# Orthogonal filter: adjoint chunks among the update slots, made in quarters of two PSUM banks each

## The edit

`make` of an H chunk among the update slots was called twice, for halves of four pieces (four banks, 64 matmul records that go round the four 32-row stripes). It is now called four times, for quarters of two pieces (two banks, 32 records that alternate between two stripes). In a slot with one chunk the makes stood behind steps 1 and 3 and stand now behind steps 0, 1, 2 and 3; the uses stay behind 5 and 7. In a slot with two chunks, steps (0, 1) made and (2, 3) used the first, (5, 6) and (7, 8) the second; now the quarters stand at (0, 1, 1, 2) and (4, 5, 5, 6), the uses at (3, 4) and (7, 8). Makes outside these slots are the same.

```diff
     chunks = AMONG.get(s, [])
-    at = [(1, 3, 5, 7)] if len(chunks) == 1 else [(0, 1, 2, 3), (5, 6, 7, 8)]
+    at = [(0, 1, 2, 3, 5, 7)] if len(chunks) == 1 else [(0, 1, 1, 2, 3, 4), (4, 5, 5, 6, 7, 8)]
     for (g, c), places in zip(chunks, at):
-        if n in places:
-            k = places.index(n)
-            yield ("make", "use")[k // 2], g, c, k % 2
+        for k, place in enumerate(places):
+            if place == n:
+                yield ("make", g, c, k) if k < 4 else ("use", g, c, k - 4)
...
                     if what == "make":
-                        for r in range(CL):
-                            yield s, ("H", g_, c_, 4 * k + r), "act"
+                        for r in range(2):
+                            yield s, ("H", g_, c_, 2 * k + r), "act"
...
+            def make_quarter(g, c, k):
+
+                phase = PHASES.index(("H", g))
+                if c == 0:
+                    pe.wait_ge(tap_in[phase % 2], 16 * (phase // 2 + 1))
+                    pe.wait_ge(w_in, 16 * weight_loads(phase))
+                half, rows = k // 2, (2 * (k % 2), 2 * (k % 2) + 1)
+                for r in rows:
+                    free(("H", g, c, 4 * half + r))
+                for m in range(8):
+                    for r in rows:
+                        key = ("H", g, c, 4 * half + r)
+                        out = ps[:, bank_of(key), 0:2 * FI * 8].rearrange("q (f c m) -> q m c f", c=2, m=8)
+                        last = pe.matmul(out[:, m],
+                                         Wt[stripe(r), 8 * half + m, :],
+                                         tap[stripe(r), phase % 2, :, FI * c:FI * c + FI], start=True, stop=True)
+                        if m == 7:
+                            last.then_inc(filled, 1)
...
                             if what == "make":
-                                make("H", g_, c_, 0, (k,))
+                                make_quarter(g_, c_, k)
```

More of the change, by code:

```diff
@@ L616, in pivot_out, with make @@
                 last.then_inc(x_ps, 1)
-            def make(kind, g, c, buf, halves_=(0, 1)):
+            def make_quarter(g, c, k):
[15 more added lines that the diff above has]
+                            last.then_inc(filled, 1)
+            def make(kind, g, c, buf):
                 k = PHASES.index((kind, g))
@@ L623, in make @@
                     pe.wait_ge(w_in, 16 * weight_loads(k))
-                for half in halves_:
+                for half in range(2):
                     for r in range(CL):
```

## The computation

```python
def cal_wfft_ortho(weight, n, cout, cin):
    vfft = jnp.fft.rfft2(weight, s=(n, n), norm='ortho')     # weight: 64 x 63 x 3 x 3, n = 34
    vfft = jnp.transpose(vfft, (2, 3, 0, 1))
    vH = jnp.conj(jnp.swapaxes(vfft, -1, -2))
    wfft = vH @ vfft
    wfft = wfft + eps[..., None, None] * jnp.eye(m, dtype=wfft.dtype)
    ortho = I - 2.0 * (vfft @ jnp.linalg.solve(wfft, vH))
    ...
W = cal_wfft_ortho(weight, n, cout, cin)
zfft = W @ xfft
```

## Baseline

| | before |
|---|---|
| median of three runs | 4872.05 us |
| profiled execution: time / span | 4858.16 us / 4856.4 us |
| mean granted TensorE clock | 0.829 of full speed |
| TensorE matmul busy | 3730.8 us, 77% of the span |
| VectorE busy | 3019.1 us, 62% |
| ScalarE busy | 1656.7 us, 34% |
| matmuls of the makes (line 631), all V and H chunks | 5120, 247.0 us busy |

### Profiler output for the unedited kernel

One profiled execution on the slowest core, in us unless ns is written; L12 is line 12 of the kernel. 1 busy time (PEld: TensorE's weight loads), 2 busy tenths in 40 slices (PEclk: granted clock), 3 DMA queues, 4 the chain that ended last, 5 costly groups with the idle time before them and its releaser, 6 DMA issues. The chain is left out here.

```text
span 4856.4 us, 105646 instructions
## 1 busy us (share of the span) xinstructions
PE 3730.8 (77%) x40048; PEld 2340.2 (48%) x40048; DVE 3019.1 (62%) x7688; ACT 1656.7 (34%) x2804; POOL 1124.5 (23%) x1747
## 2 busy tenths in 40 slices
PE   6883676788678688777787868777787862999994
PEld 5882575777567433434435353444435351333331
DVE  3258968766884317666766757666766754555555
ACT  2231424252244103233242323233242321555552
POOL 2000100000000012414122242414122233344442
PEclk9886777777766798888898989888898985999997
DMA  3110000101000230000000000000000001422224
GB/s 148 52 17 2 5 18 8 19 20 32 6 8 24 68 98 5 14 6 14 6 4 11 6 14 5 14 6 14 5 4 11 6 13 51 121 84 82 83 84 128
DMA packets 221881, 159.87 MB, mean 33 GB/s; under 512 B 166524, under 2 KB 187787, under 8 KB 219956
## 3 DMA queue, kind: packets, MB, share of 16 engines
q1 hardware_dynamic: 197240, 117.75, 9.1%
q0 software_dynamic: 20736, 27.45, 1.8%
q10 hardware_dynamic: 3456, 8.39, 0.5%
HBM read 106.34 MB, written 47.70 MB: 32 GB/s over the span
## 5 line engine op out<-in xcount | busy, mean ns | idle before, releaser
L2445 DVE TENSOR_TENSOR moe_hid<-moe_act,moe_ps 114x512 f32<-114x512 f32 x432 | 296.9, 687 | 336.6 <-ACT moe_act L2406 325.6
L1739 ACT ACTIVATE attn_probs<-attn_ps 128x1024 f32<-128x1024 f32 x320 | 300.4, 939 | 505.3 <-PE attn_ps L1423 503.5
L1423 PE MATMUL attn_ps<-attn_q2BD,attn_qk 64*128 64x512 f32 (+1 forms) x1280 | 344.6, 614 | 122.7 <-DVE halves L1996 80.4
L721 POOL MEMSET halves<- 32x48 f32 (+1 forms) x800 | 103.8, 130 | 1370.2 <-PE orth_ps L561 1336.9
L2346 PE MATMUL moe_ps<-moe_xT,moe_W 64*114 64x512 f32 x1728 | 414.6, 611 | 1.4 <-ACT moe_xT L2395 1.4
L1410 PE MATMUL attn_ps<-halves,attn_qk 64*128 64x512 f32 (+1 forms) x1280 | 358.0, 648 | 29.3 <-DVE halves L1984 18.6
L2463 POOL DMA_INDIRECT returned<-moe_y,moe_reply x288 | 275.7, 957 | 434.5 <-DVE moe_y L2434 304.1
L1330 POOL TENSOR_TENSOR attn_probs<-attn_probs,halves 128x512 f32<-128x512 f32 x128 | 148.8, 1168 | 905.7 <-ACT attn_probs L1739 905.3
L1316 POOL DMA_INDIRECT sent<-attn_parcel,attn_place_i x288 | 296.1, 1028 | 128.3 <-issue 82.4
L631 PE MATMUL orth_ps<-orth_tap,orth_Wt 32*128 32x58 f32 x5120 | 247.0, 365 | 81.9 <-DVE halves L824 35.7
L2406 ACT ACTIVATE moe_act<-moe_ps 114x512 f32<-114x512 f32 x432 | 258.1, 597 | 144.1 <-PE moe_ps L2346 135.9
(11 more groups left out here) (302 smaller groups left out, 7568.2 us busy)
## 6 DMA issues: line engine op xcount, KB each, us to landing
moe_W<-w SPq DMA_DIRECT2D x72, 342.0 KB
moe_W<-w SPq DMA_DIRECT2D x72, 171.0 KB
moe_x<-sent SPq DMA_DIRECT2D x72, 130.0 KB
sum_got<-returned SPq DMA_DIRECT2D x16, 512.0 KB, 4.4
orth_Wt<-w_taps SPq DMA_DIRECT2D x6, 1024.0 KB, 4.9
dft_tab<-dft SPq DMA_DIRECT2D x1, 4640.0 KB, 21.1
spectrum<-dft_spec SPq DMA_DIRECT2D x5, 928.0 KB
orth_E<-spectrum SPq DMA_DIRECT2D x20, 232.0 KB, 4.5
```

The source lines that it names most:

```text
L1423: last = pe.matmul(pair_banks("score", n)[:, r, late * 2 * P:4 * P], tile_of(q, 1, j)[half], q2BD[half, (TILES2 * q + t) % 2, late:2, :, : ...
L1739: act.activation(probs[:, u % RP, :, late:2].rearrange("p b i h t -> p b (i h t)"), pair_banks("score", u)[:, :, late * 2 * P:4 * P], ACT.Exp,
L2445: dve.tensor_tensor(hid[:, j % 2, c, :], act1[:, c % 3, :], ps[0:EHC, 2 * (c % 3) + 1, :], ALU.mult).then_inc(S["hid_done"], 1)
```

## Measured

The kernel needs nearly the same time, 0.3% more.

The changed kernel takes 4887.34 us (median of 19 runs), the kernel before 4872.13 us (19 runs): ratio 1.003, 95% interval [1.0019, 1.0041]. It is 15 us slower (9 to 20 us by the interval).

The account below looks back on a forecast made before the run. VectorE was taken to set the pace among update slots, with TensorE nearly gapless in the three two-chunk slots. Growth of +8 us (one-chunk slots) and +12 us (two-chunk slots) gave +20 us: 4892 us, range 4840 to 4935 us.

Parts of the forecast that it names:

- its price: TensorE time of the quarter makes: 14.7 us a chunk where it was 7.4, 103 us more for fourteen chunks.
- its gain: Most bank waits before makes in the update slots go: at best about 5 us in each of eight one-chunk slots, 40 us.
- its two sums: Net growth of the update slots: +8 us over those with one chunk, +12 us over the three with two chunks.
- Each stripe takes its own time per record, so two stripes give half the rate: H makes on TensorE: a stripe takes 230 ns a record, so a quarter lasts 3.68 us at low clock, like a half.
- A chunk costs 7.4 us more, 103 us for fourteen, at the low clock: H makes among update slots: TensorE needs 14.7 us a chunk instead of 7.4, mostly at 1.2 GHz of 2.4.
- Removing the bank waits gives at best both stalls, 5 us a slot with one chunk, 40 us: One-chunk slots: VectorE's 2.66 and 3.84 us stalls for L574, each behind a half make, would go in eight slots.
- The slots with one chunk end at 0 to +2 us each, +8 us in all: Eight one-chunk slots: idle TensorE time and removed waits cover most of the extra make time, leaving +8 us.
- The three slots with two chunks pay about 4 us each, +12 us: Three two-chunk slots: TensorE is nearly gapless, so they pay some 4 us a slot, +12 us.
- The way to a gain, makes at full clock or hidden behind VectorE: Quarters at full clock or overlapping row products on idle stripes return most of 40 us: 4840 us; chance of faster 0.28.

## Review

### Why the prediction was right in sign and size, and which steps missed

Forecast was 4892 us, slower by 20 us; measured 4887 us, slower by 15 us. The main cause: a make that goes round two 32-row stripes runs at half the rate of one that goes round four, and where TensorE sets the pace that time is paid in full. In the last slot with two chunks, the only one with no elimination on VectorE beside it, the makes went from 12.48 to 22.16 us and the slot from 54.30 to 64.96 us. That is 10.7 of the 16 us by which this part of the kernel grew between the two profiles. With half of each quarter's products left out, at the same places and with the same bank waits, the whole loss went (4856.93 us against 4867.73 us before). The kernel before with nothing but the order of the stripes changed lost 71 us (ratio 1.0146 [1.0122, 1.017]). The size of the forecast was in part luck: its price was too high, its gain was misread, and one of its two sums came out with the wrong parts.

- **Each stripe takes its own time per record, so two stripes give half the rate: right.** A quarter of 32 records took 3.67 us and a half of 64 took 3.68 us at the low clock, 2.00 and 2.02 us at the high one. The page "TensorE: Matmul & The Clock Gate" of the Trainium skill, in Part 3, Packing small matmuls, gives 3.07 times for four row tiles side by side. The factor two between two stripes and four here agrees with it in kind; no run here has one stripe alone.
- **A chunk costs 7.4 us more, 103 us for fourteen, at the low clock: too high.** The makes of all kinds rose from 247.0 to 309.3 us, TensorE's busy time by 62.7 us: about 4.5 us a chunk. The level was read from a dense stretch (1475 to 1500 us) whose two makes the change does not touch. Some quarters ran at the high clock (1.89 to 2.00 us), and two back to back overlap at the low clock: 6.33 us in place of 2 x 3.67 = 7.34 us.
- **Removing the bank waits gives at best both stalls, 5 us a slot with one chunk, 40 us: wrong as a bound in both directions.** The two stalls that it read, 2.66 and 3.84 us, are 6.5 us and not 5, and it read each as caused by the bank wait ahead of the make. With half of the products left out, so that TensorE spent on the makes what it spent before, the eight slots got 8.8 us shorter together, and the kernel 10 us (ratio 0.998 [0.9963, 0.9997]); three stalls of 1.96 us remained in the slot read, each behind an update. TensorE's wait ahead of updates was 50.2 us before and 77.9 us there. Seven pieces a step in a ring of seven banks leave an update no room to run ahead of VectorE's reads. That this is the cause follows from the ring's order and from one wait read in the trace; it was not tested with another ring. With slow makes, on the other hand, smaller waits and a finer spread save more than 40 us: 71 us were lost with two stripes and four banks waited for at once, 32 us with two banks waited for at the old places, 15 us with the quarters spread. So what they save depends on how long the make is.
- **The slots with one chunk end at 0 to +2 us each, +8 us in all: right.** The eight of them sum to +5.8 us, with +1.8 and +2.9 us in the two whose update is narrow. In the slot with one chunk that the prediction had read TensorE was busy 5.6 us more, and the length stayed (61.78 and 61.55 us). A single slot of one profile can differ by some 3 us with the same code, so only the sum bears the verdict.
- **The three slots with two chunks pay about 4 us each, +12 us: the sum right by luck, the split wrong.** The step took all three to be nearly without a gap. Two have an elimination beside them and measured 0.0 and -0.8 us, with TensorE 52.4 of 62.0 and 47.3 of 65.2 us busy before; the third paid 10.7 us. The two also met a higher granted clock in the profile after, 0.75 for 0.70 and 0.79 for 0.74. Their makes took 6.5 and 5.3 us more, and yet all of TensorE's work in them only 2.6 and 2.4 us more. With the quarters at the old places, at clocks of 0.66 and 0.73, they grew by 7.3 and 3.4 us. When halves were kept in this slot and in the three others with narrow updates, the loss fell within the noise (ratio 1.0009 [0.9994, 1.0024]).
- **The way to a gain, makes at full clock or hidden behind VectorE: it did not come.** The mean clock of the slot without elimination fell from 0.69 to 0.63. In the slots of an elimination the makes were mostly hidden, and gave next to nothing beyond that.

That four stripes work on only two banks, which would join both halves of the idea, was not tried. On it the page "TensorEngine Tiling (Array Packing)" of the Trainium skill, under Restrictions and Gotchas, says: "Different row tiles cannot access same PSUM bank simultaneously". For pieces that fill all 128 partitions, as those of a make do, no run here tries it. For pieces on different partitions the trace differs: the row products of both kernels write one bank from four stripes, 32 partitions each, and before, at 1042.68 and 1042.92 us, groups of four such records of 0.46 us start 0.24 us apart.

### What to carry to other kernels

When a group of row-tiled matmuls is cut to hold fewer PSUM banks, look at how many row stripes are left in each part: cutting from four stripes to two halved the rate here (32 records in 3.67 us, where 64 took 3.68 us), and only slots where another engine sets the pace took that nearly for free. Before a bank wait is removed, count the pieces of one step against the ring: where they equalled it here, and TensorE's work stayed the same, 50.1 us of waits ahead of the makes went and the wait ahead of the updates grew by 27.7 us. And judge each slot by the engine that sets its pace; the slot whose partner engine had no elimination paid in full (10.7 us) what the others hid.

### What the runs showed of the hardware that was not expected

- Two pairs of stripes back to back overlap at their seam. Two quarters of 32 records took 6.33 us in the first slot with two chunks, and a half 6.29 us in the kernel before with its stripes taken in pairs, both at the low clock, where a single quarter takes 3.67 us. So 1.0 us is saved. In one such half (from 1585.63 us) the second pair's first record starts at 1588.25 us, ahead of the first pair's last at 1588.88 us, though it stands behind it in the program.
- The same code at another granted clock comes with a visible difference in one slot: slot 20, which the change does not touch, took 57.76 us at 0.68 (before) and 61.00 us at 0.61 (halves kept in four slots). With the quarters at the old places it took 61.50 us at 0.58:

```profile
1484.90:1546.40 61.50, 47.66 (x1055) 42.84 (x1044) 42.30 (x159) 15.09 (x27) 6.94 (x41) 0.58 0.04 9
```

- In the slots with two chunks and an elimination beside them the clock was higher with the quarters spread than before, 0.75 for 0.70 in slot 13 and 0.79 for 0.74 in slot 14, and with the stripes taken in pairs lower, 0.66 and 0.68. Why is open: the runs do not separate the clock's cause from the layout of the work.
